# Time mix and projections of a two-layer model: one stage in place of two, on one core

## The diff under test

The two functions become one, without a barrier between them. The projections' buffers are laid over buffers of the time mix that are dead by then: `lend` allocates a tensor and gives its address back at once, so that the next `sb` lies on it, and semaphores guard the reuse. Weights, squares, scales, turns and products of projected sequences 0 and 1 are placed between the steps of the last time-mix sequences on every engine; the order of the first projected sequence becomes q, v, k. Each of the three weights has a tensor of its own. The deleted `project_phase` and the helpers that stay as they were (`high_q`, `high_k`, `copy_v`, `low_xp`, `low_k`, `by_feature`, stores) are left out here.

```diff
-def time_mix_phase(nc, psum, ident, d):
+def mix_project_phase(nc, psum, ident, d):
...
+        def lend(name, shape, dt=F32):
+            with ExitStack() as lent:
+                return lent.enter_context(nc.sbuf_tensor("pj_" + name, shape, dt))
+
+        def half(name):
+            return lend(name, [P, HC, H], F32R)
+
...
+        wp_stage = lend("w_stage", [P, 3, HC * H])
         x_in = sb("x_in", [P, TT, H])
         xn = sb("xn", [P, TT, H])
         t1 = sb("t1", [P, TT, H])
+        rows = sb("rows", [P, 4, H])
+        xs = lend("xs", [P, TT, H])
...
+        q_hi = half("q_hi")
+        xn_res = sb("xn_res", [P, TT, H])
+        q_lo = half("q_lo")
         x2 = sb("x2", [P, TT, H])
...
+            def load_xs(b):
+                sp.dma_start(xs[:, :, :], d["xn"][b].rearrange(tokens, p=P)).then_inc(xs_loaded, 16)
+
...
+            sp.wait_ge(xn_out, 16 * B)
+            sp.wait_ge(stat[A], B * STATS_A)
+            sp.wait_ge(x_turned, B * HC)
+            for n in (0, 2, 1):
+                sp.dma_start(wp_stage[:, n, :], d["w_at"][n]).then_inc(wp_in[n], 16)
+            sp.wait_ge(mix_step, B * HC)
+            sp.wait_ge(x_lo_ready, B * HC)
+            load_xs(0)
             sequence(B - 1, True, False, False)
+            sp.wait_ge(xs_turned, HC)
+            load_xs(1)
+            q_rows_out(0)
             xc_halves_out(B - 1)
+            v_rows_out(0)
+            k_rows_out(0)
+            for b in range(1, B):
+                if b + 1 < B:
+                    sp.wait_ge(xs_turned, b * HC + HC)
+                    load_xs(b + 1)
+                q_rows_out(b)
+                k_rows_out(b)
+                v_rows_out(b)
...
+                if not more:
+                    root(0)
...
             inverse_root(C, (B - 1) * STATS_C + MOMENTS + AFFINE)
+            root(1)
             low_xc(B - 1, mix)
+            for b in range(2, B):
+                root(b)
...
+            def squares(b):
+                act.wait_ge(xs_loaded, b * 16 + 16)
+                for j in range(TT):
+                    if b or j > 1:
+                        act.wait_ge(sq_ready, b * TT + max(j - 1, 0))
+                    act.activation(junk[:, j % 2, :], xs[:, j, :], ACT.Square, accum_out=sq[:, j:j + 1]).then_inc(sq_ready, 1)
+
+            def scaled(b):
+                act.wait_ge(root_ready, b + 1)
+                for j in range(TT):
+                    act.activation(xs[:, j, :], xs[:, j, :], ACT.Copy, scale=rstd_p[:, j:j + 1]).then_inc(xs_ready, 1)
+
+            def high_wp(n):
+                act.wait_ge(wp_in[n], 16)
+                act.activation(wp_hi[n][:, :, :].rearrange("p k n -> p (k n)"), wp_stage[:, n, :],
+                               ACT.Copy).then_inc(wp_hi_ready[n], 1)
+
+            def high_xp(b):
+                bank = HC if b else 0
+                for c in range(HC):
+                    act.wait_ge(xs_turned, b * HC + c + 1)
+                    act.activation(xp_hi[b % 2][:, c, :], psum[bank + c][:, :], ACT.Copy,
+                                   scale=vecs[:, V_W1, c:c + 1]).then_inc(xp_hi_ready, 1)
+
...
+            norm_x2(B - 2)
+            squares(0)
+            gate_r(B - 1, True)
+            scaled(0)
+            split_xc(B - 2, xcT)
+            act.wait_ge(v_done, B * HC)
+            high_wp(0)
+            high_xp(0)
+            gate_rc(B - 2, xcT)
             norm_x2(B - 1)
+            act.wait_ge(r_done, B * R)
+            act.wait_ge(vmix_step, B * (HC + 1))
+            high_wp(2)
+            high_q(0)
+            squares(1)
             split_xc(B - 1, mix)
+            act.wait_ge(rc_out, 16 * B)
+            copy_v(0)
+            scaled(1)
+            high_wp(1)
             gate_rc(B - 1, mix, True)
+            high_xp(1)
+            high_k(0)
+            for b in range(1, B):
+                high_q(b)
+                if b + 1 < B:
+                    squares(b + 1)
+                    scaled(b + 1)
+                high_k(b)
+                if b + 1 < B:
+                    high_xp(b + 1)
+                copy_v(b)
 
...
+            def mean(b):
+                dve.wait_ge(sq_ready, b * TT + TT)
+                dve.tensor_scalar(mean_sq[:, :], sq[:, :], 1.0 / H, RMS_EPS, ALU.mult, ALU.add).then_inc(mean_ready, 1)
+
+            def low_wp(n):
+                dve.wait_ge(wp_hi_ready[n], 1)
+                dve.tensor_tensor(wp_lo[n][:, :, :].rearrange("p k n -> p (k n)"), wp_stage[:, n, :],
+                                  wp_hi[n][:, :, :].rearrange("p k n -> p (k n)").bitcast(F32),
+                                  ALU.subtract).then_inc(wp_lo_ready[n], 1)
+
...
+            def low_q(b):
+                bank = HC if b else 0
+                for m in range(HC):
+                    dve.wait_ge(q_hi_ready, b * HC + m + 1)
+                    if m == 0:
+                        dve.wait_ge(*((q_lo_out, b * 16 * 4) if b else (x2_out, 16 * B)))
+                    dve.tensor_tensor(q_lo[:, m, :], psum[bank + m][:, :], q_hi[:, m, :].bitcast(F32),
+                                      ALU.subtract).then_inc(q_lo_ready, 1)
+
...
+                else:
+                    mean(0)
...
             sequence(B - 1, True, False, False)
+            low_wp(0)
+            low_xp(0)
             dve.wait_ge(xc_turned, (B - 1) * HC)
             norm_x2(B - 1)
             scales(C, B * STATS_C, (B - 1) * 2 + 1)
+            low_wp(2)
+            low_q(0)
+            mean(1)
+            low_wp(1)
+            low_xp(1)
+            low_k(0)
+            for b in range(1, B):
+                low_q(b)
+                if b + 1 < B:
+                    mean(b + 1)
+                low_k(b)
+                if b + 1 < B:
+                    low_xp(b + 1)
 
...
+            def turn_xs(b):
+                pe.wait_ge(xs_ready, b * TT + TT)
+                for c in range(HC):
+                    if b == 0:
+                        pe.wait_ge(x2_step, (B - 1) * 2 * TT + TT)
+                    elif b == 1:
+                        pe.wait_ge(rc_ready, B * TT + c + 1)
+                    else:
+                        pe.wait_ge(q_lo_ready, (b - 1) * HC + c + 1)
+                    for j in range(TT):
+                        i = pe.transpose(psum[(HC if b else 0) + c][:, j * P:(j + 1) * P], xs[:, j, c * P:(c + 1) * P], ident)
+                    i.then_inc(xs_turned, 1)
+
...
+            def q(b):
+                pe.wait_ge(xp_lo_ready, b * HC + HC)
+                by_feature(0, b, HC if b else 0, None, q_done)
+
+            def k(b):
+                if b < 2:
+                    by_feature(1, b, 0, (k_lo_ready, 0) if b else (v_ready, 0), k_done)
+                else:
+                    by_feature(1, b, 0, (v_ready, (b - 1) * TT), k_done)
+
+            def v_tokens(b):
+                pe.wait_ge(wp_lo_ready[2], 1)
+                for j in range(TT):
+                    pe.wait_ge(*((k_lo_ready, b * HC + j + 1) if b else (q_lo_ready, j + 1)))
+                    for kk in range(HC):
+                        cols = slice(j * P, (j + 1) * P)
+                        last = mm3(pe, psum[j][:, :], xp_hi[b % 2][:, kk, cols], xp_lo[b % 2][:, kk, cols],
+                                   wp_hi[2][:, kk, :], wp_lo[2][:, kk, :], kk == 0, kk == HC - 1)
+                    last.then_inc(vp_done, 1)
 
...
-            sequence(0, False, True)
+            sequence(0, False)
             with pe.Fori(1, B - 1) as b:
-                sequence(b, True, True)
-            sequence(B - 1, True, False)
+                sequence(b, True)
+            v(B - 1)
+            pe.wait_ge(rc_ready, (B - 1) * TT)
+            r(B - 1)
+            time_row(B - 1)
+            pe.wait_ge(r_ready, B * TT)
+            turn_xc(B - 2)
+            turn_xs(0)
+            rc(B - 2)
+            q(0)
             pe.wait_ge(rc_ready, B * TT)
             turn_xc(B - 1)
+            v_tokens(0)
             rc(B - 1)
+            turn_xs(1)
+            k(0)
+            for b in range(1, B):
+                q(b)
+                k(b)
+                if b + 1 < B:
+                    turn_xs(b + 1)
+                v_tokens(b)
 
...
-        time_mix_phase(nc, psum, ident[:, :], d)
-        project_phase(nc, psum, ident[:, :], d)
+        mix_project_phase(nc, psum, ident[:, :], d)
...
```

More of the change, by code:

```diff
@@ L78, in sem @@
             return signals[-1]
-        with ExitStack() as shared:
-            w_stage = shared.enter_context(nc.sbuf_tensor("tm_w_stage", [P, 3, HC * H], F32))
-        xn_res = sb("xn_res", [P, TT, H])
-        t2 = sb("t2", [P, TT, H])
[L85 to L98, removed]
+        def lend(name, shape, dt=F32):
[3 more added lines that the diff above has]
+            return lend(name, [P, HC, H], F32R)
+        xc_hi = sb("xc_hi", [P, HC, S], F32R)
+        xc_lo = sb("xc_lo", [P, HC, S], F32R)
+        mix = sb("mix", [P, HC, S])
+        t2 = sb("t2", [P, TT, H])
+        wp_stage = lend("w_stage", [P, 3, HC * H])
```

(178 more changed lines are left out.)

214 lines of the change are left out of this document (2 added, 212 removed).

## The computation

```python
x = layernorm(x_in)                      # [4, 512, 512]
# first layer, of which the time mix is:
x1 = _ln(x, ln1_g, ln1_b); xln = _ln(x1, tm_g, tm_b)
mix = xln * time_first + _shift(xln) * (1 - time_first)
v = xln @ Wv;  r = sigmoid(mix @ Wr)
vmix = einsum('bth,th->bh', v, dec)[:, None, :]
x2 = x + r * (vmix @ Wo + bo)
xc = _ln(_ln(x2, ln2_g, ln2_b), cm_g, cm_b)
rc = sigmoid(xc @ Wcr)                   # used later: x2 + rc * vc
# second layer, of which the projections are:
xn = rmsnorm(x, w_ln1)
q = xn @ Wq.T;  k = xn @ Wk.T;  v = xn @ Wv.T
# then 16-head causal attention, Wo, and a mixture of 8 experts (2 per token)
```

## Where the time went without the edit

| what | value |
|---|---|
| median of 3 runs | 1926.33 us (1916.52 to 1930.53) |
| profiled execution, its own time | 1919.03 us |
| span of its trace | 1917.0 us |
| PE busy | 1684.8 us (88%) |
| DVE busy | 1154.5 us (60%) |
| ACT busy | 1035.3 us (54%) |
| POOL busy | 539.8 us (28%) |
| mean granted TensorE clock | 0.958 |

### Profiler output for the unedited kernel

How to read it: one execution, slowest core, us unless ns; L and a number is a source line. 1 busy time by engine, 2 the same in 40 slices (tenths; PEclk the granted TensorE clock), 3 DMA queues, 4 the chain that set the end, 5 groups by cost and what they waited for, 6 DMA issues and landing times. The chain is left out here.

```text
span 1917.0 us, 26936 instructions
## 1 busy us (share of the span) xinstructions
PE 1684.8 (88%) x9206; PEld 1432.2 (75%) x9206; DVE 1154.5 (60%) x2173; ACT 1035.3 (54%) x1810; POOL 539.8 (28%) x679
## 2 busy tenths in 40 slices
PE   2888759985999999989999885899999999999997
PEld 2666548864777777777777764789898989898996
DVE  6677522215677767667767463566657575657562
ACT  5455343412566666666666441565656565656562
POOL 3344210000112221221121235333424344433332
PEclk9899979998999999999999998899999999999998
DMA  5455347988336443474445333567768686868672
GB/s 197 116 163 172 98 176 194 238 221 247 89 108 184 119 122 113 112 206 118 123 114 162 90 93 84 213 235 239 243 231 268 209 273 204 277 195 280 213 243 44
DMA packets 114694, 336.72 MB, mean 176 GB/s; under 512 B 29215, under 2 KB 29215, under 8 KB 100338
## 3 DMA queue, kind: packets, MB, share of 16 engines
q1 hardware_dynamic: 93266, 295.86, 47.4%
q0 software_dynamic: 16752, 31.29, 9.3%
q10 hardware_dynamic: 4592, 8.52, 1.2%
HBM read 264.37 MB, written 77.41 MB: 178 GB/s over the span
## 5 line engine op out<-in xcount | busy, mean ns | idle before, releaser
L2086 DVE TENSOR_TENSOR ex_w_lo<-ex_stage,ex_w_hi 128x1024 fp32r<-128x1024 f32 x207 | 249.0, 1237 | 166.9 <-ACT ex_w_hi L1998 158.9
L1230 POOL TENSOR_SCALAR_AFFINE_SELECT hd_p_full<-hd_p_full 128x128 f32<-128x128 f32 (+1 forms) x192 | 95.5, 520 | 448.8 <-ACT hd_p_full L1367 448.5
L1926 POOL TENSOR_TENSOR ex_a_lo<-ex_a,ex_a_hi 128x256 fp32r<-128x256 f32 x128 | 92.5, 746 | 289.1 <-ACT ex_a_hi L2020 288.9
L52 PE MATMUL bank<-ex_x_hi_a,ex_w_hi 128*128 128x256 f32 x512 | 146.7, 287 | 4.9 <-DVE ex_x_lo_a L2103 4.4
L53 PE MATMUL bank<-ex_x_lo_a,ex_w_hi 128*128 128x256 f32 x512 | 145.8, 285 | 0.0
L54 PE MATMUL bank<-ex_x_hi_a,ex_w_lo 128*128 128x256 f32 x512 | 145.8, 285 | 0.0
L52 PE MATMUL bank<-ex_x_hi_b,ex_w_hi 128*128 128x256 f32 x512 | 145.3, 284 | 0.0
L54 PE MATMUL bank<-ex_x_hi_b,ex_w_lo 128*128 128x256 f32 x512 | 144.9, 283 | 0.0
L53 PE MATMUL bank<-ex_x_lo_b,ex_w_hi 128*128 128x256 f32 x512 | 144.9, 283 | 0.0
L1995 ACT ACTIVATE ex_w_hi<-ex_stage 128x1024 fp32r<-128x1024 f32 x134 | 133.8, 1048 | 1.6 <-DMA ex_stage<-in_w_moe 1.6
L52 PE MATMUL bank<-hd_x_hi,hd_up_hi 128*128 128x512 f32 x256 | 105.5, 412 | 27.1 <-DVE hd_a L1457 21.4
(11 more groups left out here) (316 smaller groups left out, 5060.6 us busy)
## 6 DMA issues: line engine op xcount, KB each, us to landing
ex_stage<-in_w_moe SPq DMA_DIRECT2D x69, 1536.0 KB, 7.2
first_w<-in_w_moe SPq DMA_DIRECT2D x23, 1536.0 KB, 7.3
hd_qk<-scratch_qk SPq DMA_DIRECT2D x64, 384.0 KB, 4.2
hd_raw<-in_w_up SPq DMA_DIRECT2D x64, 256.0 KB, 2.8
hd_raw<-in_w_dn SPq DMA_DIRECT2D x64, 256.0 KB, 2.7
scratch_qk<-pj_q_hi SPq DMA_DIRECT2D x32, 256.0 KB, 4.9
scratch_qk<-pj_k_hi SPq DMA_DIRECT2D x32, 256.0 KB, 4.6
tm_x_in<-in_x SPq DMA_DIRECT2D x4, 1024.0 KB, 5.7
```

Source lines behind the costliest of these rows:

```text
L52: pe.matmul(out, lhsT=w_hi, rhs=x_hi, start=first, stop=False)
L1230: pool.affine_select(out=p_full[:, i % 2, at:at + blocks * P], in_=p_full[:, i % 2, at:at + blocks * P], compare_op=ALU.is_ge, fill=0.0, b ...
L1926: pool.tensor_tensor(a_lo[:, chunk.par, m, :], a[:, m, :], a_hi[:, chunk.par, m, :].bitcast(F32), ALU.subtract).then_inc(wide_lo_ready, 1)
L2086: return dve.tensor_tensor(dst, src, hi.bitcast(F32), ALU.subtract)
```

## Forecast, written ahead of the run

TensorE was taken to bound the stretch except around the barrier: 34.5 us of waits plus 7 us of low clock, minus 10.5 us left over, gives 31 us; less 1 us for copies, 1896 us, range 1884 to 1909 us.

## Timing with the edit

Faster: a run takes 1.6% less time than it did.

| | before | after |
|---|---|---|
| median | 1926.24 us (1916.52 to 1930.53) | 1892.89 us (1890.08 to 1899.22) |
| ratio | 1 | 0.9842, 95% interval 0.9819 to 0.9864 |
| span of the profiled execution | 1917.0 us | 1888.3 us |
| last matmul of the projections ends at | 422.1 us | 389.9 us |
| first instruction of the heads stage | 433.8 us | 403.0 us |

What follows compares the result with a forecast made beforehand.

Steps and rivals of the forecast that it cites:

- The waits of 16.0, 11.0, 4.3 and 3.2 us: TensorE idle at 195 to 300 us, for scaled rows, low halves of xc, last t2, first projected x; 34.5 us in all.
- About 4.5 us stay before the second last rc, 2 us before v of the first projected sequence, 1 us before the second turn: Waits of TensorE expected to be left over; 4.5 us of 6.7 us before that rc, as only one turn goes in.
- The low clock gives back 4 us: it costs 7 and 3 stay: TensorE around the barrier partly at 1.2 GHz: estimated cost 7 us, of which 3 us were expected left over.
- From sequence 1 on the old order goes on without a gap: Projections from sequence 1 keep their old order, which already ran without a gap at full clock; nothing gained there.
- The change removes no matmul: TensorE's matmuls all stay; the forecast gain came only from waits and low clock.
- forecast sum of 30 us: 31 us saved on TensorE's path to the end of the projections, less 1 us for added copies.
- 1 us for added copies: Added copies on ScalarE and VectorE, 1 us taken off the 31 us gain.
- stalls handed on through the in-order queues: Splits and stores ahead on VectorE and SyncE: 15 us more stall, about 1941 us; slower by over 1% had chance 0.03.

## Looking back

### Why the forecast of 1896 us was right, and by which sum

The change made the kernel 33 us faster mainly because TensorE no longer stands idle around the end of the time mix: 21.9 of the 32.2 us by which the projections end earlier are waits that are gone. Before, from the turn of xc of the third sequence (210 us) to the end of the projections, it waited 34.6 us; after, 12.7 us. (A turn is 16 transposes on TensorE.) Over that stretch the account is, from the two traces:

| | before | after | difference |
|---|---|---|---|
| waits | 34.6 | 12.7 | -21.9 us |
| low clock (rc, turns and first q over their full-clock times) | 9.0 | 4.4 | -4.6 us |
| pace of the 12 projection products (11.36 and 11.04 us) | 136.3 | 132.5 | -3.8 us |
| sum | | | -30.3 us |

The stretch is 211.9 us before and 181.4 us after, 30.5 us less; another 1.7 us come from ahead of it. Together they are the 32.2 us by which the last projection matmul ends earlier. Ahead of the stretch six products of v and r at full clock are 0.3 us shorter each, but the 1.7 us can't be put down to that. The other kernels' traces reach the same turn between 206.3 and 209.4 us, and two of them, whose v and r have the slow pace, reach it at 207.3 and 208.2 us.

- *The waits of 16.0, 11.0, 4.3 and 3.2 us are removed, except one.* Right, and both halves of the change are needed. With one stage but no interleaving the 16.0 us were gone, the others were back (13.1, 4.5 and 2.8 us), and the kernel took 1915.3 us: 0.9961 of before, against 0.9842 with the interleaving. By the end of the projections the missing barrier and the early loads bring 11.3 us (3.8 us of pace is in that) and the interleaving 20.9 us. Before that run I had put the interleaving at 10 to 13 us: the gaps it fills also hold the clock down behind them, which cost another 2.5 us in the last rc and 1.7 us in the first q.
- *About 4.5 us stay before the second last rc, 2 us before v of the first projected sequence, 1 us before the second turn.* The first was 4.1 us and 0.8 us ahead of the turn put into it; the other two didn't appear.
- *The low clock gives back 4 us: it costs 7 and 3 stay.* 4.6 us by the rows, 9.0 before and 4.4 after, so both levels were put too low. The 7 us came from 22 matmuls in a window of 10 us against 45. Of the 22, 10 were transposes of 128 columns, and TensorE stood idle for 3.2 us of the window, so that count is no measure of the clock.
- *From sequence 1 on the old order goes on without a gap.* This step failed. In that stretch stands a new wait of 7.9 us, and a turn of 3.6 us behind it in place of 1.9 us. TensorE's order from there is the old one, but k of the first sequence now comes behind the second turn, where it came ahead of it. On SyncE the load of the third sequence stands behind the 12 stores of that k, as it did before. It was issued 15.4 us after its buffer was free then and 24.8 us now: 11.6 us of waiting for k and 13.1 us of issuing its stores. With the load moved ahead of these stores the wait was gone and the kernel took 1883.6 us, 9.3 us less by the medians (8.3 us in the traces), as expected from the rows. A kernel with that k ahead of the second turn again was not run.
- *The change removes no matmul*, and I took their time as fixed. It was not: 233 ns a matmul before, 227 ns after. Where weights and moving operands lie a multiple of 256 bytes apart the pace is 227 ns, and the new layout happens to put them so. It brought 3.8 us in the projections. Inserting 32 bytes between them in the changed kernel brought the 233 ns back (1898.9 us); moving one 128-byte buffer away in the kernel before brought 227 ns in the projections (1920.9 us against 1923.7 us of the kernel before beside it). The paces are shown by the rows; of the whole times, the first difference is within the intervals and the second at their edge.

So the forecast sum of 30 us and the measured 33 us agree partly by luck. A loss of 9.6 us that was not seen stands against a gain of 3.8 us from the pace, which I had taken as fixed. It also stands against 2.6 us of waits that I had left over and that were not there, 2.3 us more given back by the low clock than forecast (the new wait's own low clock aside), 1 us for added copies that doesn't show, and 1.7 us from ahead of the stretch. From the 32.2 us of the projections' end to the 28.7 us between the two traces, 3.5 us are lost behind it; the medians differ by 33.4 us. The 4.7 us between trace and medians are less than the kernel before scatters over its own executions (1916.5 to 1930.5 us).

The way in which I had said the kernel could become slower, stalls handed on through the in-order queues, did show in this one place on SyncE. With 9.6 us it only shortened the gain.

### What to carry to other kernels

When two stages are merged, check every queue and not only that of the bottleneck. A load can keep its place behind a dozen stores and still come too late, because what those stores wait for is now made later: here the load of 1 MB went out 24.8 us after its buffer was free, for 15.4 us before. Filling gaps on TensorE was worth more than their length here: behind waits of 4.1 and 7.9 us the work ran at the low clock at first, behind one of 0.8 us it did not. A change of buffer layout changes the pace of matmuls whose operands it moves against each other; compare the distance of their starts at full clock in both traces before a gain is credited to the schedule.

### What the runs showed of the hardware

- The pace of back-to-back float32r matmuls of 128x128 by 128x512 with a new stationary operand each time depends on the distance between the two operands' places in SBUF: 227.5 ns at a multiple of 256 bytes, 229.6 ns at 64 bytes more, 232 to 234.7 ns at most others, and 237.8 ns at 4 bytes more, at a granted clock of 1.00. Moving both together changes nothing. I don't know the mechanism. The Trainium skill says, in TensorE: Matmul & The Clock Gate, section Step-by-step: what each phase is for: "Loading the next tile's weights doesn't steal SBUF read bandwidth from the running matmul." No run here looks at the ports themselves, but the dependence on the distance suggests that the two reads are not wholly independent.
- The Trainium skill, in TensorE: Matmul & The Clock Gate, section Back-to-back issue gap, gives for 512 columns 518 cycles (216 ns) as the gap of an isolated matmul, and about 131 ns a matmul for a stream of weight loads and matmuls. This case's stream of such pairs never came below 227 ns; why it is slower than both, and whether float32r has a part in it, no run shows.
- SyncE took 13.1 us to issue 12 stores, 1.1 us each. The Trainium skill, in Trainium Kernel Development and Optimization, section Key Constraints, says that issuing from several engines saves only the sequencer's issue time; here that issue time was 13.1 of the 24.8 us by which the load came behind the freeing of its buffer. That another engine's queue would have saved it no run shows.
- After a wait of 7.9 us a turn of 16 transposes took 3.6 us, and 1.9 us without one; the granted clock of the window around it was 0.75, a mix of the 1.2 and 2.4 GHz levels.
